# Moving GpSimd's copies, the statistics of a later batch and the constant rows within an attention and MLP layer

### What does this kernel compute?

```python
def _L0_attn_ref(hidden_states, W_basis, W_v, b_v, W_o, b_o):
    latent = hidden_states @ W_basis.T
    v = hidden_states @ W_v.T + b_v
    ...
    scores = jnp.einsum('bqr,bkr->bqk', latent, latent) * (1.0 / math.sqrt(R))
    scores = jnp.where(causal[None, :, :], scores, -jnp.inf)
    att = jax.nn.softmax(scores, axis=-1)
    y = jnp.einsum('bqk,bhkd->bhqd', att, v)
    ...
    out = y @ W_o.T + b_o
def _L0_ffn_ref(x, ...):
    h = jax.nn.silu(_tlin(x, w1_w, w1_s)) * _tlin(x, w2_w, w2_s)
    h = jax.nn.gelu(_tlin(h, h1_w, h1_s), approximate=False)
    h = jax.nn.gelu(_tlin(h, h2_w, h2_s), approximate=False)
    return _tlin(h, w3_w, w3_s)
x = x + _layernorm(_L0_attn_ref(_layernorm(x, axis=-1), ...), axis=-1)
x = x + _layernorm(_L0_ffn_ref(_layernorm(x, axis=-1), ...), axis=-1)
```

### Which lines change?

- GpSimd: one row of constants is written after VectorE's first normalisation, the other after the first batch's copies; the power for batch 1 stands ahead of those copies. In each step the power for the attention's norm comes first, then the copies of the high latents, then the low weights, then the second four diagonal masks.
- VectorE: the statistics of the batch three on (of the residual sum in the sixth step) stand between the maxima instead of at the end of the step; both halves of the low latents stand together, ahead of the statistics of the attention's output; the maximum over the low weights is taken in the step that forms them; the fold of the value weights follows the statistics of batch 1.
- TensorE: the first step waits for the second row of constants.

```diff
             pool.wait_ge(ln1_rstd, 2)
-            st.then(pool.memset(lat_l1[0][R:R + 1, :].bitcast(F32), -0.5))
-            pool.memset(lat_l1[1][R:R + 1, :].bitcast(F32), -0.5).then_inc(consts_ready, 1)
+            pool.wait_ge(xn_dve_ready, HALVES)
+            pool.memset(lat_l1[0][R:R + 1, :].bitcast(F32), -0.5).then_inc(consts_ready, 1)
             pool.wait_ge(consts_ready, 1)
...
+            rstd1(1)
             copy_hm(0, 0)
-            rstd1(1)
             copy_hm(0, 1)
+            pool.wait_ge(hm_ready, HALVES)
+            pool.memset(lat_l1[1][R:R + 1, :].bitcast(F32), -0.5).then_inc(consts_ready, 1)
+            pool.wait_ge(consts_ready, 2)
             for j in range(GT):
                 causal(0, j)
             for b in range(B):
...
                 elif b + 2 == B:
                     rstd_both(0)
+                if b > 0:
+                    rstd_post(b - 1)
+                else:
+                    rstd1(2)
+
                 if b + 1 < B:
                     copy_hm(b + 1, 0)
                     copy_hm(b + 1, 1)
-                if b > 0:
-                    rstd_post(b - 1)
-                if b == 0:
-                    rstd1(2)
-                causal(b, 4)
-                causal(b, 5)
-                causal(b, 6)
-                causal(b, 7)
                 for k in w_at[b]:
                     lo_weights(k)
+                for j in range(GT, NT):
+                    causal(b, j)
...
                 n = b + 1
                 lo_lat(n, 0)
+                lo_lat(n, 1)
                 if b > 0:
                     last = post_stats(b - 1, range(2, NG))
-                lo_lat(n, 1)
                 take_max(n, 0, 1)
...
-                take_max(n, 5, 6, 7, 8, 9, 10, 11)
+                take_max(n, 5)
+                next_stats(b, 0)
+                take_max(n, 6, 7, 8)
+                ins = next_stats(b, 1)
+                take_max(n, 9, 10)
+                next_variance(b, ins)
+                take_max(n, 11)
                 join_max(n)
                 post_stats(b, range(0, 2))
+                weigh_lo(b)
                 if b > 0:
-                    weigh_lo(b - 1)
                     add_x1(b - 1)
+
+            def next_stats(b, half):
+
                 if b + 3 < B:
-                    ln1_stats(b + 3, 0)
-                    ln1_variance(b + 3, ln1_stats(b + 3, 1))
+                    return ln1_stats(b + 3, half)
+                if b + 3 == B:
+                    v.wait_ge(x1_ready, 1)
+                    return x1_stats(half, at=GT * half)
+
+            def next_variance(b, ins):
+                if b + 3 < B:
+                    ln1_variance(b + 3, ins)
                 elif b + 3 == B:
-
-                    v.wait_ge(x1_ready, 1)
-                    x1_stats(0)
-                    both_variance(0, x1_stats(1, at=GT))
+                    both_variance(0, ins)
...
             normalise_first(1, range(5, 8))
-            fold_values()
             ln1_stats(1, 0)
             ln1_variance(1, ln1_stats(1, 1))
+            fold_values()
             take_max(0, 0, 1, 2, 3)
...
             post_variance(B - 2, post_stats(B - 2, range(2, NG)))
-            st.then(weigh_lo(B - 2))
             v.tensor_reduce(lo_max[:], lo_parts[:], AX_X, ALU.max).then_inc(flag_step, 1)
...
                     scores(b, 4)
                     pe.wait_ge(w_x_ready, 1)
+                    pe.wait_ge(consts_ready, 2)
                 max_scores(n, 0, 1)
```

### What does the profiler show before the change?

The page is one execution under the profiler, slowest core; times in us unless marked ns, Lnnn a source line. Parts: engine busy times, 40 slices in busy tenths (PEclk is TensorE's granted clock), DMA queues, the critical chain, the costliest instruction groups (busy, mean ns, idle before and its releaser), DMA issues.

```text
span 539.5 us, 7730 instructions
## 1 busy us (share of the span) xinstructions
PE 506.1 (94%) x2324; PEld 390.9 (72%) x2324; DVE 412.7 (76%) x1166; ACT 416.5 (77%) x728; POOL 133.3 (25%) x160
## 2 busy tenths in 40 slices
PE   5878999989999989999999999999999999999993
PEld 4546766657566567888888888888888888888781
DVE  6868789788797576797797787877967977976754
ACT  3668677687675489798898898898897987988862
POOL 5326245343454202020210211211211202102021
PEclk9999999999999999999999999999999999999997
DMA  6740000000000000000000000000000000000001
GB/s 174 250 119 1 2 0 1 1 2 0 1 1 1 2 1 1 0 1 19 20 0 19 19 0 19 19 0 19 19 0 19 0 19 19 0 19 19 0 21 40
DMA packets 19097, 11.76 MB, mean 22 GB/s; under 512 B 897, under 2 KB 17666, under 8 KB 19074
## 3 DMA queue, kind: packets, MB, share of 16 engines
q1 hardware_dynamic: 19074, 11.48, 7.1%
HBM read 7.28 MB, written 4.19 MB: 21 GB/s over the span
## 4 chain that ended last, share of the span: by engine, by line
PE 75%; DVE 17%; ACT 3%; issue 2%; POOL 1%; DMA 1%; POOLq 0%; DVEq 0%; ACTq 0%
PE ps_h L1196 42%; PE ps_yt L1028 6%; PE ps_g L1196 5%; PE ps_y L1196 5%; PE ps_u L1196 5%; PE ps_max L988 2%; DVE max_junk L694 2%; DVE x_sb L733 2%; DVE lat_hl L683 2%; DVE lat_l L686 2%; PE ps_s L1010 2%; DVE bn L640 2%; DVE post_bn L711 2%; PE ps_prep L1041 2%; PE ps_s L1012 1%
## 5 line engine op out<-in xcount | busy, mean ns | idle before, releaser
L1196 PE MATMUL ps_h<-h_hi,w_hi 128*128 128x512 f32 x512 | 201.3, 393 | 1.7 <-ACT h_full L556 1.1
L1196 PE MATMUL ps_h<-h_lo,w_hi 128*128 128x512 f32 x512 | 199.4, 389 | 0.0
L1196 PEld LDWEIGHTS ps_h<-h_hi,w_hi 128*128 128x128 f32 x512 | 96.2, 188 | 22.7 <-DVE h_lo L813 1.7
L1196 PEld LDWEIGHTS ps_h<-h_lo,w_hi 128*128 128x128 f32 x512 | 96.2, 188 | 19.3
L359 POOL TENSOR_TENSOR ln_rstd<-ln_var,minus_half 128x8 f32<-128x8 f32 (+1 forms) x19 | 27.9, 1466 | 238.5 <-DVE ln_var L251 238.5
L807 DVE SCALAR_TENSOR_TENSOR h_full<-ps_u,scales,gate 128x512 f32<-128x512 f32 x64 | 47.7, 748 | 44.1 <-ACT gate L545 44.1
L1028 PE MATMUL ps_yt<-probs,xa 128*128 128x512 f32 (+1 forms) x192 | 74.4, 491 | 0.7 <-POOL probs L348 0.7
L556 ACT ACTIVATE h_full<-ps_h,scales 128x512 f32<-128x512 f32 x64 | 44.1, 690 | 25.7 <-PE ps_h L1196 14.0
L440 ACT ACTIVATE probs<-ps_s 128x512 f32<-128x512 f32 (+1 forms) x96 | 45.0, 492 | 24.2 <-PE ps_s L1012 23.5
L818 DVE TENSOR_TENSOR h_lo<-h_full,h_hi 128x512 fp32r<-128x512 f32 x64 | 44.4, 709 | 16.5 <-ACT h_hi L561 16.4
L988 PE MATMUL ps_max<-lat_hh 128*128 128x512 f32 (+2 forms) x96 | 46.5, 499 | 10.9 <-DVE row_max L694 8.3
(11 more groups left out here) (115 smaller groups left out, 939.6 us busy)
## 6 DMA issues: line engine op xcount, KB each, us to landing
out_dram<-x_sb SPq DMA_DIRECT2D x16, 256.0 KB, 2.3
x_sb<-x_dram SPq DMA_DIRECT2D x7, 512.0 KB, 3.5
w_raw<-w_mlp_t_dram SPq DMA_DIRECT2D x1, 2816.0 KB, 12.2
x_sb<-x_dram SPq DMA_DIRECT2D x2, 256.0 KB, 3.2
w_basis<-w_basis_dup_t_dram SPq DMA_DIRECT2D x1, 64.0 KB, 3.6
w_v_sb<-w_v_dram SPq DMA_DIRECT2D x1, 64.0 KB
w_o_sb<-w_o_t_dram SPq DMA_DIRECT2D x1, 64.0 KB
w_vx<-b_v_dram SPq DMA_DIRECT2D x1, 0.5 KB
```

What stands on the lines that cost most here:

```text
L1196: ins = pe.matmul(bank, w[:, chunk, cols], h[:, k, :], start=(k == 0 and n == 0), stop=(k == len(weights) - 1 and n == len(passes) - 1))
```

### How long did it take before?

| | us |
|---|---|
| median of three runs | 541.9 |
| the profiled execution's own time | 541.26 |
| its span | 539.5 |
| TensorE (PE) busy | 506.1 (94%) |
| VectorE (DVE) busy | 412.7 (76%) |
| ScalarE (ACT) busy | 416.5 (77%) |
| GpSimd (POOL) busy | 133.3 (25%) |
| TensorE's products for the maxima (L988) idle, waiting for VectorE's maxima (L694) | 8.3 |

### What did the forecast say?

TensorE was taken to bound the attention stage at about 21.5 us per batch, waiting once per period for VectorE. Stalls of 6.8 us plus perhaps 0.3 gave 541.9 - 7 = 535 us, between 532 and 539.5.

### Did it help?

New time over old: 0.9843, so faster.

The changed kernel takes 533.06 us (median of four runs, 531.7 to 535.53) beside 541.81 us for the kernel before: a ratio of 0.9843, 95% interval 0.980 to 0.9886. The profiled execution took 533.56 us, its span is 531.8 us, and the granted TensorE clock over it is 0.987 (before 0.995).

A forecast was written before the change was run, and what follows sets the result against it.

The forecast's parts named there:

- the start and step 0: GpSimd's memsets behind the first norm were to give perhaps 0.3 us more; no term was given for step 0.
- the stall of 1.1 to 1.3 us: TensorE's wait for VectorE's late first maxima in each period; taking 2.5 us out of VectorE's tail should remove it.
- maxima stretched by GpSimd's copies: Slower case, with late masks in two-weight batches: each period loses some 2 us, wins 1.2, ends near 546; slower 0.06.
- GpSimd's new order: Costs only if GpSimd masks late: its work ends at 101.4 or 102.7, the mask waited until 102.68; just fits.
- The stalls: TensorE's waits in batches 0 to 5: five of about 1.2 us, one of about 0.8, together 6.8 of 8.3 us.
- the maximum over the low weights taken out of the end of the stage: Claimed to give nothing, as VectorE idles at the end of the attention stage.

### Why was the prediction right, and where its reasons were not?

The forecast was 535 us in a range of 532 to 539.5, and 533.06 us was measured. The direction and the place held. The size came out right by luck in part, since two errors offset each other: steps 1 to 6 gave 10.4 us instead of 6.8, and the start and step 0 lost 2.8 us instead of gaining 0.3. (A step runs from TensorE's latents of one batch to those of the next. Steps are numbered from 0, so that the fourth step is step 3.)

*The main cause.* In steps 1 to 6 of the attention stage TensorE no longer waits for VectorE's maxima: 5.5 us of the whole wait of 8.3 lay there and are gone, and the 2.6 us that are left lie in the start and in step 0. The steps shortened from 21.5 to 19.7 us, and TensorE's share of the chain that ended last rose from 75% to 90%. It takes two things at once: the statistics of a later batch out of VectorE's tail, and GpSimd's copies out of the moment in which VectorE needs its next small operations. With these two alone the kernel took 532.35 us beside 543.6, a ratio of 0.9805 (0.9776 to 0.9833), as much as the whole change gives (0.9843, 0.980 to 0.9886). GpSimd's exchange of power and copies was not run by itself.

*The step that failed: the statistics alone were to end the stall of 1.1 to 1.3 us.* They do not. With that part alone the kernel took 541.62 us beside 543.6, a ratio of 0.9975, and gained 0.7 us over steps 1 to 6. The third product no longer waits, but the fifth then idles for 1.41 us, since two small operations of VectorE between the maxima, `ln_bias` for the next norm and `post_v` for the norm of the attention's output, stand beside GpSimd's copies and take 0.98 and 1.01 us instead of 0.15 to 0.17. The forecast named maxima stretched by GpSimd's copies only as a price that the change might bring; the small operations were stretched in the kernel before already. TensorE, VectorE and GpSimd there, in its second step (50 to 54 us) and its fourth:

```profile
50.58 0.40 PE L988 MATMUL ps_max<-lat_hh 128*128 128x384 f32 x1
...
53.94 0.47 PE L988 MATMUL ps_max<-lat_hh 128*128 128x512 f32 x1 [1.40 <-DVE row_max L694]
```

```profile
50.75 0.98 DVE L653 SCALAR_TENSOR_TENSOR ln_bias<-ln_mean,ln_rstd 128x8 f32<-128x8 f32 x1
...
51.74 1.01 DVE L719 TENSOR_TENSOR post_v<-post_bn 128x8 f32<-128x8 f32 x1
...
93.77 0.68 DVE L686 TENSOR_TENSOR lat_l<-ps_prep,lat_hh 64x512 fp32r<-64x512 f32 x1
...
94.93 0.67 DVE L653 SCALAR_TENSOR_TENSOR ln_bias<-ln_mean,ln_rstd 128x8 f32<-128x8 f32 x1
```

```profile
50.67 2.05 POOL L339 TENSOR_TENSOR lat_hm<-lat_hh,ones 64x512 fp32r<-64x512 f32 x2
...
93.53 2.03 POOL L339 TENSOR_TENSOR lat_hm<-lat_hh,ones 64x512 fp32r<-64x512 f32 x2
```

In the second step the third product does not wait, and the fifth waits 1.40 us: there VectorE's tail holds nothing up, and the operations stretched beside the copies alone kept the step at 21.36 us. In the fourth step, from which the forecast was worked out, `ln_bias` for eight columns ended when the copies did (95.60 and 95.56).

The operations held up have two inputs in SBUF (in these rows, tiles named `ps_` lie in PSUM, where TensorE writes its products, the others in SBUF). Beside the same copies a low latent, with one of its inputs in PSUM, kept its 0.68 us in the kernel before (at 93.77), and four tiles of statistics, with one input, kept 0.86 us in the changed kernel (at 96.06). The Trainium skill, in the page SBUF — State Buffer, section "Who interferes with whom", says that a VectorE instruction with two SBUF inputs contends with a GpSimd instruction that reads SBUF, and that one with at most one SBUF input, outside the 2-port modes, does not. The trace agrees: 0.98 and 1.01 us with two such inputs, 0.68 and 0.86 us, unchanged, with one. That GpSimd's order is the cause is shown by the runs; that the two inputs are the reason rests on these rows, and no run changed the inputs alone.

*GpSimd's new order was taken to have only a price, if it masked late.* That price was judged rightly: in two of the three later steps with two low weights GpSimd was ready 0.18 and 0.19 us before the probabilities, and in the third TensorE waited for no mask. But the new order also gives. With all of the change but the statistics the kernel took 537.41 us beside 543.6, a ratio of 0.9883: `ln_bias` is back at 0.15 us, and the residual sum, at 2.18 us for eight tiles, no longer stands beside the low weights (3.08 us beside one, in every second step before).

*The stalls were mis-sized.* Six of them at 0.8 to 1.2 us, 6.8 us in all, were forecast; the steps shortened by 1.64, 1.83, 1.81, 1.85, 1.79 and 1.51 us, 10.4 us in all. The idle time in front of two products of the fourth step, 1.10 and 0.22 us, was less than the shift: from the third product to the fifth alone TensorE gained 0.46 us (2.23 us before, 1.77 after). And step 1, held by its fifth product alone, gave 1.64 us, nearly as much as the others.

*The start was taken to gain 0.3 us and step 0 to stay as it was; together they lost 2.8.* Of the 2.2 us in step 0, 1.3 us are the same contention, made by the change itself: GpSimd's power for the norm of batch 2 now stands ahead of its copies, so VectorE's `ln_bias`, which needs it, meets the copies and the low weights and takes 2.41 us. With GpSimd's order of step 0 alone put back it takes 0.16 us and the step 19.87 us. The other 0.85 us come with a lower granted clock. Windows of the kernel before, then of the changed one (columns: stretch, length, busy time of PE, PEld, DVE, ACT and POOL, granted clock, DMA share, GB/s):

```profile
16.00:18.00 2.00, 1.15 (x8) 0.94 (x7) 1.76 (x6) 0.78 (x2) 0.82 (x1) 1.00 1.05 394
...
28.00:30.00 2.00, 0.90 (x4) 0.66 (x4) 1.99 (x10) 1.92 (x4) 0.11 (x1) 1.00 0.47 141
30.00:32.00 2.00, 1.46 (x6) 0.72 (x6) 1.90 (x10) 0.60 (x1) 0.89 (x1) 1.00 0.66 199
```

```profile
16.00:18.00 2.00, 1.75 (x6) 1.59 (x7) 0.99 (x5) 0.60 (x1) 0.34 (x1) 0.60 1.05 396
18.00:20.00 2.00, 2.00 (x9) 1.83 (x9) 1.11 (x4) 1.82 (x6) 0.85 (x3) 0.55 1.10 351
...
28.00:30.00 2.00, 0.32 (x2) 0.32 (x3) 1.96 (x8) 2.00 (x6) 0.00 (x0) 1.00 0.51 153
30.00:32.00 2.00, 2.00 (x4) 0.91 (x3) 1.90 (x12) 0.50 (x2) 0.31 (x1) 0.51 0.55 165
32.00:34.00 2.00, 2.00 (x7) 1.44 (x5) 1.23 (x5) 0.60 (x1) 2.00 (x2) 0.64 0.32 97
```

In the changed kernel the clock is granted at about half, 1.2 of 2.4 GHz, in two stretches of 3 to 4 us. The first lies in the start. There the first latents came at 10.24 to 10.61 us in the three kernels with the new start (the changed one and two variants of it) and at 10.91 to 11.40 in the three with the old one, so the new order seems to win something. But the way from there to the latents of step 0 took 14.40 to 14.42 us instead of 12.95. How much of these 1.45 us is the clock and how much the order was not tried. Nor is a lost clock the change's alone: over its span the kernel before was granted 0.987 to 0.995 in its 13 runs beside the experiments, the changed one 0.984 to 0.992 in its four.

*What was to give nothing gave nothing:* the maximum over the low weights taken out of the end of the stage. With it left in place the last stretch took 35.25 us, without it 35.42.

### What carries over to other kernels?

When a wait is taken away, look for the next operation on the same engine that would have been late anyway, and what it stands beside: here VectorE's tail and GpSimd's copies held up TensorE's products in turn, and either part alone gave less than both. Read more than one step of the trace: in the second the tail held nothing up, and the copies' part stood alone. A tiny operation that takes several times its usual duration (0.98 us against 0.16) was the sign of contention here, to be read before the sum is made. In this kernel GpSimd's copies and low weights stand better beside VectorE's reductions from PSUM (0.69 us for 512 columns beside the copies, at 97.04, as elsewhere) than beside its operations with two SBUF inputs. Put such an order through the first step too, where the dependencies differ.

### What did the runs show of the hardware that was not expected?

- `ln_bias`, begun at 34.16 us in step 0 of the changed kernel beside the first of two copies, ended at 36.57 us, with the first low weight (35.28, two in 2.50 us): it was held through three GpSimd instructions. In the fourth step of the kernel with the statistics moved alone, two operations were each held for about one copy (0.98 and 1.01 us beside 2.04 us for two), and a third of 0.16 us passed between them.
- The half clock at 16 to 20 us stood in all three profiles with the new start and in none of the three with the old one. That at 30 to 34 us stood in four of six, behind the same idle 1.71 us of TensorE: of two kernels with one program up to there, one with the statistics moved alone and one with GpSimd's exchange as well, the first kept its clock and had a step 0 of 19.02 us, the second 19.85. What decides it was not tried.
